# Attention and a quantised feed-forward layer on eight cores: interleaved Q and K rows, a mask spread by a product, packed and later weights

## The diff under test

Rows: product row k of dimension d stands on partition 6d + k, no longer on 16k + d. x and the projection weights are loaded with two neighbouring channels on a partition (4 KB of x, 2 KB of a unit's packed K and Q weights in one piece); x is loaded a second time in its old layout for the last addition. The mask is loaded on one partition and spread over 128 by a product with ones and a VectorE copy. w1's pieces 1, 2 and 3 are loaded later, its halves 4 to 7 are summed in the slots 0 to 3, w2's halves in the slots 4 to 11, and the mean of w1 is made in slot 3.

```diff
-MEAN_SLOT = 1
+MEAN_SLOT = 3
-W1_CLIP_SLOT = {3 + n: n for n in range(8)}
-W2_SLOT = {1: 0, 2: 1, 6: 2, 7: 3, 8: 4, 9: 5, 10: 6, 11: 7}
+W1_CLIP_SLOT = {5 + n: n for n in range(8)}
+W1_SLOT = {0: 4, 1: 5, 2: 6, 3: 7}
+W2_SLOT = {4: 0, 5: 1, 6: 2, 7: 3, 8: 4, 9: 5, 10: 6, 11: 7}
...
-                    eng.dma_start(k_rows[DH * k:DH * (k + 1), o], k_parts[:, o, i]).then_inc(loaded[o], 16)
+                    eng.dma_start(k_rows[k:R_BIAS:NPROD, o], k_parts[:, o, i]).then_inc(loaded[o], 16)
...
-                    eng.dma_start(q_rows[DH * k:DH * (k + 1), o], q_parts[:, o, i]).then_inc(loaded[o], 16)
+                    eng.dma_start(q_rows[k:R_BIAS:NPROD, o], q_parts[:, o, i]).then_inc(loaded[o], 16)
...
-                sp.dma_start(xs[:], x[0].rearrange("(k p) t -> p k t", p=P)).then_inc(x_loaded, 16)
-                sp.dma_start(wqkv[:, 1], wk.rearrange("(k p) c -> p k c", p=P)).then_inc(wk_loaded, 16)
-                sp.dma_start(wqkv[:, 0], wq.rearrange("(k p) c -> p k c", p=P)).then_inc(wq_loaded, 16)
-                sp.dma_start(mb[:], mask[0].partition_broadcast(P)).then_inc(mask_loaded, 16)
-                sp.dma_start(wqkv[:, 2], wv.rearrange("(k p) c -> p k c", p=P)).then_inc(wv_loaded, 16)
+                sp.dma_start(xs[:], x[0].rearrange("(p k) t -> p k t", k=CT)).then_inc(x_loaded, 16)
+                for o in range(UB):
+                    sp.dma_start(wqk_sb[:, o], wqk[o].rearrange("(p k) c -> p k c", k=CT)).then_inc(wqk_loaded[o], 16)
+                sp.dma_start(wv_sb, wv.rearrange("(p k) c -> p k c", k=CT)).then_inc(wv_loaded, 16)
...
                 load_weight(0, 0)
-                load_weight(0, 1)
...
                 sp.wait_ge(q_left_loaded, 16 * POOL_LOADS)
-                load_weight(0, 2)
-                load_weight(0, 3)
+                load_weight(0, 1)
                 move_row(0)
-                load_weight(1, 0)
                 move_row(1)
...
                 load_q(1, 2)
+                load_weight(0, 2)
                 move_row(4)
+                load_weight(0, 3)
...
+                sp.wait_ge(v_ready, 2)
+                sp.dma_start(xs[:], x[0].rearrange("(k p) t -> p k t", p=P)).then_inc(x_again, 16)
                 for head in range(5, H):
                     move_row(head)
-                    if head < 4 + WCH:
-                        load_weight(1, head - 4)
+                    if head < 5 + WCH:
+                        load_weight(1, head - 5)
...
+                pe.wait_ge(ones_ready, 1)
+                pe.wait_ge(mask_loaded, 16)
+                pe.matmul(misc[:], ones[0:1], m_row[:], start=True, stop=True).then_inc(mask_spread, 1)
                 pe.wait_ge(x_loaded, 16)
...
+                pe.wait_ge(mb_ready, 1)
                 for t in range(TT):
...
+                dve.wait_ge(mask_spread, 1)
+                dve.tensor_copy(mb[:], misc[:]).then_inc(mb_ready, 1)
...
+                act.dma_start(m_row[:], mask).then_inc(mask_loaded, 16)
                 act.dma_start(aux_in, mask[0].partition_broadcast(P * AUX_T // T)).then_inc(aux_loaded, 16)
...
-                for n in range(2, 2 * WCH):
+                for n in range(2, WCH):
                     abs_sum(0, n)
                 for slot in range(H):
                     exps(slot, 0)
...
                     exps(slot, 1)
                     if slot in SUMS_SLOT:
                         sums_evac(SUMS_SLOT.index(slot))
+                    if slot in W1_SLOT:
+                        abs_sum(0, W1_SLOT[slot])
                     if slot in W2_SLOT:
                         abs_sum(1, W2_SLOT[slot])
...
+                pool.memset(ones[:], 1.0).then_inc(ones_ready, 1)
+                pool.wait_ge(ones_ready, 1)
                 pool.memset(k_rows[R_BIAS:P].rearrange("p a b c -> p (a b c)").bitcast(F32), TWO_ONES).then_inc(rows_ready, 1)
...
                 pool.wait_ge(b2_loaded, 16)
-                pool.wait_ge(v_ready, 2)
-                pool.wait_ge(k_ready, UB)
+                pool.wait_ge(x_again, 16)
```

More of the change, by code:

```diff
@@ L71, with build @@
 REWARM = 6
-def build(nc, x, mask, wq, wk, wv, bias, w1, b1, ln_g, ln_b, w2, b2, out):
+def build(nc, x, mask, wqk, wv, bias, w1, b1, ln_g, ln_b, w2, b2, out):
     with ExitStack() as ctx:
@@ L83, in build @@
         xs = sb("xs", [P, CT, T])
+        m_row = sb("m_row", [1, T])
         mb = sb("mb", [P, T])
@@ L121, in carve @@
             return early[:, at[0] - words:at[0]]
-        wqkv = carve(3 * CT * C).rearrange("p (w k c) -> p w k c", w=3, k=CT)
+        wqk_sb = carve(2 * CT * C).rearrange("p (o k c) -> p o k c", o=UB, k=CT)
+        wv_sb = carve(CT * C).rearrange("p (k c) -> p k c", k=CT)
         qf, kf = carve(T), carve(T)
@@ L165, in build @@
         prod = [pv, misc]
-        x_loaded, wq_loaded, wk_loaded, wv_loaded = sem("x_loaded"), sem("wq_loaded"), sem("wk_loaded"), sem("wv_loaded")
+        x_loaded, x_again, wv_loaded = sem("x_loaded"), sem("x_again"), sem("wv_loaded")
+        wqk_loaded = [sem(f"wqk_loaded{o}") for o in range(UB)]
+        ones_ready, mask_spread, mb_ready = sem("ones_ready"), sem("mask_spread"), sem("mb_ready")
         mask_loaded, aux_loaded = sem("mask_loaded"), sem("aux_loaded")
@@ L304, in project @@
                 def project(bank, w, o, c):
-                    return pe.matmul(st[:, bank], wqkv[:, w, c, P * o:P * (o + 1)], xs[:, c], start=(c == 0), stop=(c == CT - 1))
+                    return pe.matmul(st[:, bank], wqk_sb[:, o, c, P * (1 - w):P * (2 - w)], xs[:, c], start=(c == 0), stop=(c == CT - 1))
                 def max_scores(head, i):
@@ L413, in _ @@
                 idle(sm[:, 0], WARM)
+                pe.wait_ge(ones_ready, 1)
+                pe.wait_ge(mask_loaded, 16)
+                pe.matmul(misc[:], ones[0:1], m_row[:], start=True, stop=True).then_inc(mask_spread, 1)
                 pe.wait_ge(x_loaded, 16)
                 def project_unit(o):
-                    for w, loaded, ready in ((1, wk_loaded, k_ready), (0, wq_loaded, q_ready)):
-                        pe.wait_ge(loaded, 16)
+                    pe.wait_ge(wqk_loaded[o], 16)
+                    for w, ready in ((1, k_ready), (0, q_ready)):
                         for c in range(CT):
@@ L427, in _ @@
                     for c in range(CT):
-                        mm = pe.matmul(bank[:, C * (t % 2):C * (t % 2 + 1)], xs[:, c, P * t:P * (t + 1)], wqkv[:, 2, c],
+                        mm = pe.matmul(bank[:, C * (t % 2):C * (t % 2 + 1)], xs[:, c, P * t:P * (t + 1)], wv_sb[:, c],
                                        start=(c == 0), stop=(c == CT - 1))
@@ L604, in _ @@
                 dve.tensor_tensor(aux_rows[lo], aux_left[lo], aux_rows[lo], ALU.subtract).then_inc(aux_ready, 1)
+                dve.wait_ge(mask_spread, 1)
+                dve.tensor_copy(mb[:], misc[:]).then_inc(mb_ready, 1)
                 def split_qk(o):
                     dve.wait_ge(k_ready, o + 1)
-                    dve.wait_ge(mask_loaded, 16)
+                    if o == 0:
+                        dve.wait_ge(mb_ready, 1)
                     ge(dve, k_lo, o)
@@ L997, in _ @@
                 pool.wait_ge(q_rows_set, 1)
-                pool.memset(ones[:], 1.0)
                 pool.memset(minus_half[:], -0.5)
@@ L1098 @@
     repeated = {
-        "wq": by_dim(L0_cond_Wq), "wk": by_dim(L0_cond_Wk), "wv": turned(L0_cond_Wv), "bias": np.asarray(L0_cond_b),
+        "wqk": np.ascontiguousarray(np.concatenate([by_dim(w).reshape(C, UB, P).transpose(1, 0, 2) for w in (L0_cond_Wk, L0_cond_Wq)], axis=2)), "wv": turned(L0_cond_Wv), "bias": np.asarray(L0_cond_b),
         "w1": turned(L0_ffn_w1), "b1": np.asarray(L0_ffn_b1), "ln_g": np.asarray(L0_ffn_ln_g),
```

## What the kernel has to compute

```python
Q, K, V = (einsum('oc,bct->bto', W, x) for W in (Wq, Wk, Wv))    # 256 x 256 each
att = (Q K^T / 4 + b) * mask + (1 - mask) * -1e30                # per head, 512 x 512
y = softmax(att) V                                               # back to 256 x 512
def bitlinear158(x, w, b):      # rows of x rounded to 8 bits after an RMS norm,
    ...                         # w rounded to -1, 0, 1 after dividing by mean(|w|)
h = gelu(silu(bitlinear158(y, w1, b1)))                          # 256 x 2048
out = x + bitlinear158(layer_norm(h, ln_g, ln_b), w2, b2)        # w1, w2: 4 MB each
```

## Baseline

| what | us |
|---|---|
| median of 4 runs | 147.2 (145.86 to 149.02) |
| profiled execution, its own time | 146.79 |
| its span on the slowest core (core 7) | 145.0 |
| spans of the eight cores | 140.2 to 145.0 |
| TensorE busy | 115.3 (80%) |
| VectorE busy | 97.7 (67%) |
| ScalarE busy | 88.2 (61%) |
| GpSimd busy | 64.7 (45%) |
| first product on the rows (head 0) | 29.53 |
| first exponential (slot 0) | 40.14 |

### One profiled run, no edit

The page is one execution under the profiler, slowest core; times in us unless marked ns, Lnnn a source line. Parts: engine busy times, 40 slices in busy tenths (PEclk is TensorE's granted clock), DMA queues, the critical chain, the costliest instruction groups (busy, mean ns, idle before and its releaser), DMA issues.

```text
span 145.0 us, 1967 instructions; the slowest of 8 cores (140.2 to 145.0 us)
## 1 busy us (share of the span) xinstructions
PE 115.3 (80%) x623; PEld 44.4 (31%) x623; DVE 97.7 (67%) x186; ACT 88.2 (61%) x129; POOL 64.7 (45%) x135
## 2 busy tenths in 40 slices
PE   6579993079894789998999999979939909499891
PEld 2133840012221123232333344534312203255450
DVE  5565732068996748999799934693499686678912
ACT  3000989005676736779989998923895899529130
POOL 8960556002232325777754292670494401696000
PEclk9999999855799659999999999999996995959999
DMA  4888999368699998595000000049000000000011
GB/s 144 159 115 278 353 179 183 90 217 362 191 206 122 128 128 244 138 309 220 5 1 1 1 5 1 7 145 407 32 2 0 0 0 0 0 0 0 5 72 72
DMA packets 8509, 16.39 MB, mean 113 GB/s; under 512 B 1284, under 2 KB 4756, under 8 KB 7732
## 3 DMA queue, kind: packets, MB, share of 16 engines
q1 hardware_dynamic: 7972, 15.49, 41.3%
q0 software_dynamic: 240, 0.66, 2.5%
q10 hardware_dynamic: 288, 0.13, 1.0%
HBM read 12.46 MB, written 0.52 MB: 90 GB/s over the span
## 4 chain that ended last, share of the span: by engine, by line
PE 29%; DMA 22%; issue 12%; DVE 11%; POOL 8%; SPq 8%; ACT 8%; POOLq 0%; DVEq 0%
DMA mb<-mask 8%; PE sm L321 8%; DMA q_rows<-max_row 7%; DMA k_rows<-probs 7%; DVE negmax L625 5%; PE st L334 5%; PE pv L350 4%; SPq L219 4%; ACT probs L942 3%; PE st L513 3%; PE st L526 3%; PE misc L539 2%; SPq L224 2%; POOL spare L1028 2%; POOL xs L1041 2%
## 5 line engine op out<-in xcount | busy, mean ns | idle before, releaser
L625 DVE TENSOR_REDUCE negmax<-sm 128x1 f32<-128x512 f32 x64 | 42.1, 686 | 14.6 <-PE sm L321 13.5
L868 ACT ACTIVATE probs<-st 128x1024 f32<-128x1024 f32 x32 | 32.4, 1024 | 11.5 <-PE st L334 10.8
L321 PE MATMUL sm<-k_rows,q_rows 128*128 128x512 bf16 x64 | 27.7, 442 | 8.7 <-DMA k_rows<-probs 6.6
L334 PE MATMUL st<-q_rows,k_rows 128*128 128x512 bf16 x64 | 20.3, 401 | 3.7 <-DMA q_rows<-max_row 3.7
L859 ACT ACTIVATE spare<-raw 128x1024 bf16<-128x1024 f32 x16 | 16.8, 1050 | 8.8 <-DMA raw<-w 8.8
L1013 POOL CAST max_parts<-negmax 128x4 bf16<-128x4 f32 x16 | 4.0, 250 | 31.4 <-DVE negmax L625 31.4
L409 PE MATMUL sm<-zeros 128*128 128x512 bf16 x37 | 14.0, 533 | 4.9 <-ACT probs L931 3.7
L1028 POOL TENSOR_SCALAR raw<-raw,wstat 128x512 int16<-128x512 f32 x24 | 16.5, 704 | 0.0
L321 PEld LDWEIGHTS sm<-k_rows,q_rows 128*128 128x128 bf16 x64 | 6.4, 101 | 27.8 <-DVE negmax L625 16.6
L350 PE MATMUL pv<-probs,vone 128*32 128x256 f32 x192 | 14.9, 392 | 0.0
L306 PE MATMUL st<-xs,probs 128*128 128x512 f32 x16 | 10.1, 792 | 2.6 <-DMA probs<-wk 2.6
(11 more groups left out here) (150 smaller groups left out, 195.1 us busy)
## 6 DMA issues: line engine op xcount, KB each, us to landing
raw<-w SPq DMA_DIRECT2D x8, 1024.0 KB, 7.5
k_rows<-probs SPq DMA_DIRECT2D x11, 128.0 KB, 6.0
q_rows<-probs SPq DMA_DIRECT2D x8, 128.0 KB, 6.4
q_rows<-ln_g SPq DMA_DIRECT2D x1, 1024.0 KB, 6.8
k_rows<-ln_b SPq DMA_DIRECT2D x1, 1024.0 KB, 8.7
xs<-x SPq DMA_DIRECT2D x1, 512.0 KB, 4.0
q_rows<-probs POOLq DMA_DIRECT2D x4, 128.0 KB, 7.5
out<-raw SPq DMA_DIRECT2D x2, 256.0 KB, 2.0
```

Of the source, the lines that this page charges most:

```text
L321: pe.matmul(sm[:, i % 2], q_rows[:, o, hl, P * i:P * (i + 1)], k_rows[:, o, hl], start=True, stop=True).then_inc(sm_ready, 1)
L334: mm = pe.matmul(st[:, i], k_rows[:, o, hl, P * i:P * (i + 1)], q_rows[:, o, hl], start=True, stop=True)
L625: dve.tensor_reduce(negmax[:, head % 2, i:i + 1], sm[:, i % 2], AX, ALU.max, negate=True).then_inc(sm_read, 1)
L868: act.activation(probs[:, head % (2 * GH), 2 * half:2 * half + 2], st[:, 2 * half:2 * half + 2], ACT.Exp).then_inc(exp_done, 1)
```

## On the chip

The changed kernel is slower: ratio to the kernel before 1.10, 95% interval 1.091 to 1.109, about 160 us against 146.2.

The account below looks back on a forecast made before the run. Bound by Q/K row copies before slot 0, then by TensorE, VectorE and ScalarE in lockstep: 147.2 + 11 for late w1 pieces - 5 at the start = 153 us, 80% range 146 to 159.

Parts of the forecast that it names:

- The start: Up to slot 0: quicker row copies and the mask as a product together gain 4 to 5 us.
- The last copy: Last Q/K row copy before slot 0: lands in a median 6.0 us instead of 9.85, with one w1 piece fewer ahead.
- The mask and the packed loads: Before slot 0: mask product ends by 13.73 us, but VectorE is busy until about 12.3, then copies; gain 0.5 us.
- Slot 1's exponentials: ScalarE sums half 4 first; its piece lands about 54 us, so they start near 55 in the old frame, not 42.81.
- The fourth piece ... costs another 2 to 3 us in the same way. Together 11 us.: Slot 2: w1's fourth piece is issued only after row 4, costing 2 to 3 us; total loss 11 us.
- so some is hidden ... 8.4 later: Slot 3 already waited for row 3 until 51.1 us; its exponentials come at 60.6 against 52.2, 8.4 later.
- the forecast for slot 3: Slot 3's exponentials, old frame: 55 + 2.1 + 1.2 + 2.1 = 60.6 us, before the fourth piece's cost and the start's gain.

## Review

### Why the prediction was right in its direction and wrong in its size

The prediction was 153 us in a range of 146 to 159, with slower at 0.70; about 160 us was measured, outside the range. The direction held, and so did the mechanism, two waits of ScalarE for weight pieces that are issued late. But the second wait was priced at half of what it cost, less of the first was hidden than forecast, and a third wait, for the mean of w1, was not in the sum.

**The main cause of the slowdown.** Halves 4 and 6 of w1 are summed by ScalarE in slots 0 and 2, in program order ahead of the next exponentials, while their 1 MB pieces are issued late: piece 2 (the third) behind row 3 and four row copies, piece 3 (the fourth) behind row 4. With both pieces issued early, right behind piece 1, and nothing else altered, the mean span of the cores fell from 155.7 us to 140.6, below the 142 of the kernel before. With piece 2 alone early it was 145.6. The Trainium skill, PSUM — Partial Sum Buffer, section "Engine vs sequencer instructions", says that ScalarE's queue is strictly first in, first out. The trace agrees: on core 7 the scores of slot 1 were ready at 37.1 us and their exponentials began at 47.8, right behind the sum, for which ScalarE idled 11 to 13 us on the eight cores.

**The start: right in sum, by two misses that cancel.** Forecast were 4 to 5 us less up to slot 0, nearly all of it from quicker row copies and 0.5 from the mask; measured 5.2 (38.9 to 33.7). By the first product on the rows, which came 4.7 us sooner, the parts were others. The copies brought 6.5 us: 4.6 by the interleaving (30.2 with the old contiguous rows, 25.6 with the new ones, both with the weights' old order) and 1.9 by piece 1 of w1 standing behind them (25.6 to 23.7). The last copy on core 7 took 4.5 us to land, where 6.0 was forecast, and the median fell from 6.0 to 2.5. The mask and the packed loads lost 1.8 us (30.2 with them and the old rows, 28.4 before).
**The mask and the packed loads: forecast as a small gain, in fact a loss.** Half a microsecond was to be gained. On the mean of the cores the projections start 1.6 us sooner (6.7 against 8.3), but the masked K starts at 13.6 instead of 13.1: VectorE's bias work begins 1.2 us later (9.6 against 8.5), as it waits for a bias that is issued one DMA later, and the copy of the mask is added. With only these loads, the mask's product and the second x changed, the spans were 145.2 against 141.8 before, and the first product on the rows came at 30.2 instead of 28.4. Most of these 1.8 us are in flight: on the mean of the cores the last copy into the k rows of the first eight heads took 11.2 us to land against 9.6. Why it did, and where the rest of the 3.4 us comes from, stays open.

**Slot 1's exponentials: right.** They were forecast near 55 us less the gain at the start, about 50, for the third piece's late issue and landing; measured 49.4 on the mean of the cores.

**The step that failed: "The fourth piece ... costs another 2 to 3 us in the same way. Together 11 us."** Up to slot 3 the loss was to be 8.4 us and these 2 to 3. On the mean of the cores, without the start's gain, it was 10.2 + 5.2 = 15.4 us, about 4.5 more. Of these, 2.9 are the wait for the fourth piece. The step from slot 2's exponentials to slot 3's was 8.2 us, and 2.8 in the kernel with both pieces issued early, so that the wait cost 5.4 us. On core 7 the piece was issued 1.4 us after the start of slot 2's exponentials and took 5.0 us to land; the exponentials covered 2.4 us of that, and ScalarE idled for the other 4.1. On the other cores it idled up to 5.6 us.

The remaining 1.6 us are in "so some is hidden ... 8.4 later". The first wait's loss, 12.2 us at slot 1, was to shrink to 8.4 at slot 3, because the old kernel waited there for row 3 anyway; on the mean of the cores 12.6 shrank only to about 10. The old times were taken from core 7, whose step from slot 1 to slot 3 was 9.4 us before the change, against 8.2 on the mean. (The terms as printed, 55 + 2.1 + 1.2 + 2.1, also make 60.4 and not 60.6.)

On core 7 alone the forecast for slot 3, 60.6 + 2.5 - 4.5 = 58.6 us, nearly held at 58.1, but by luck: slot 1 came 2.7 us sooner than forecast, and the step from slot 1 to slot 3 took 10.4 us instead of 8.1.

**A term that was missing.** The prediction put nothing for the mean's new place. TensorE makes the mean of w1 at the end of slot 3, right after ScalarE's last sum, and stood 6 to 8 us for it. The step from slot 3 to slot 4 was 6.5 us instead of 4.0, and with the mean one slot later the spans fell by 2.2 us. Slot 3's 10.2 us and this step's 2.5 make the 12.7 us by which slot 4 was late. The spans grew by 13.5 us; the last 0.8, behind slot 4, is not traced to a cause.

### What to carry to other kernels

Before a piece of work that waits for a transfer is moved between the steps of a paced loop, write down for its slot when its transfer is issued and what stands ahead of it, on the issuing engine as well as on the queue; a wait there stops everything that the engine does next. If that transfer is itself issued behind something that the loop makes, the loop waits for itself. Size each such wait by itself, from the time of issue, the time to landing and the work that covers it: here two pieces issued late cost 15.1 us, and the second one twice what was put for it. Take the steps of the old kernel on all cores, as one core's lateness there looks like slack, and look at every consumer that moved with the work (here the mean) as a term of its own.

### What the runs showed of the hardware

The time of a 128 KB copy from 128 partitions into 16 depended strongly on where the 16 lay: a median of 5.7 to 7.7 us into neighbours, 2.4 to 3.7 us at a stride of 6, in otherwise equal kernels. I had counted on the last copy falling to the old median of 6.0 us, not on the median itself falling to less than half.

TensorE's granted clock was lower in and behind the long waits. By windows of core 7 (window; its length; busy us and count of PE, PEld, DVE, ACT, POOL; granted clock, where 1.00 is 2.4 GHz; DMA share; GB/s), after:

```profile
33.00:48.00 15.00, 4.38 (x18) 1.33 (x16) 5.74 (x12) 3.35 (x5) 1.93 (x10) 0.76 0.57 175
48.00:65.00 17.00, 10.07 (x36) 2.96 (x40) 5.71 (x13) 9.04 (x13) 1.54 (x8) 0.61 0.52 172
65.00:100.00 35.00, 34.39 (x283) 11.62 (x278) 28.82 (x65) 32.24 (x43) 22.40 (x56) 1.00 0.27 92
```

and before:

```profile
33.00:48.00 15.00, 11.69 (x41) 3.42 (x41) 12.23 (x25) 10.03 (x15) 3.76 (x20) 0.84 0.92 212
48.00:65.00 17.00, 15.68 (x99) 4.38 (x97) 13.92 (x30) 10.86 (x13) 9.43 (x27) 0.80 0.89 191
65.00:100.00 35.00, 32.98 (x298) 12.75 (x297) 26.06 (x63) 29.30 (x41) 19.29 (x45) 1.00 0.19 67
```

After 4.4 busy us in 15, the clock averaged 0.61 in the next window, much of which must have been at 1.2 GHz, against 0.80 before the change; from 65 us on both had the full 1.00. So the waits cost a little speed just behind them and nothing later, which fits a difference between the kernels that stays near 13 us from slot 4 to the end.
